# Attention on eight cores: the value matmuls of a step in two groups of 256 queries

## The diff under test

The order of a step is now: key scores 0, tile, key scores 1, values 0, tile, tile, values 1, tile. The values of a step are two calls of four matmuls each, over 256 queries instead of 512; their weights are the same 128 x 32 and are loaded for both. Both calls write to the same bank. The waits stand before the first call, the count that releases the exponentials' buffer behind the second. The accumulation is started by the first call of the first step of a pass.

```diff
@@ -2414,7 +2414,7 @@
 TQ = HALF // P
 UNITS = HG * TQ * 2
 STEP_UNITS = UNITS // TB
-STEP_ORDER = (("keys", 0), "tile", ("keys", 1), "tile", "values", "tile", "tile")
+STEP_ORDER = (("keys", 0), "tile", ("keys", 1), ("values", 0), "tile", "tile", ("values", 1), "tile")
 OUT_STEP = 2
 
 
@@ -2694,19 +2694,22 @@
                                           q_st[rows, s, r, q * HALF:(q + 1) * HALF], start=True, stop=True)
                 mm.then_inc(st_mm.sem, 1)
 
-            def values(step):
+            def values(step, r):
                 h, t = step // TB, step % TB
 
-                if t == 0:
-                    if h % 2 == 0:
-                        pe.wait_ge(*v_copied.upto(h // 2 + 1))
-                    if h:
-                        pe.wait_ge(*ot_ready.upto(h))
-                pe.wait_ge(*exped.upto(2 * step + 2))
+                if r == 0:
+                    if t == 0:
+                        if h % 2 == 0:
+                            pe.wait_ge(*v_copied.upto(h // 2 + 1))
+                        if h:
+                            pe.wait_ge(*ot_ready.upto(h))
+                    pe.wait_ge(*exped.upto(2 * step + 2))
+                cols = slice(r * HALF // 2, (r + 1) * HALF // 2)
                 for j in range(HG):
-                    mm = nc.tensor.matmul(m.ps[32 * j:32 * j + 32, PV_BANK:PV_BANK + HALF], v_st[:, h // 2 % 2, t, j, :],
-                                          prob[:, step % SLOTS, j, :], start=(t == 0), stop=(t == TB - 1))
-                mm.then_inc(pv_mm.sem, 1)
+                    mm = nc.tensor.matmul(m.ps[32 * j:32 * j + 32, PV_BANK + cols.start:PV_BANK + cols.stop], v_st[:, h // 2 % 2, t, j, :],
+                                          prob[:, step % SLOTS, j, cols], start=(t == 0 and r == 0), stop=(t == TB - 1 and r == 1))
+                if r:
+                    mm.then_inc(pv_mm.sem, 1)
 
             def turn_outputs(h, bank):
                 pe.wait_ge(*ot_ready.upto(h + 1))
@@ -2737,14 +2740,14 @@
                     if what == "tile":
                         if tiles:
                             fill(tiles.pop(0))
-                    elif what == "values":
-                        if step:
-                            values(step - 1)
-                    else:
+                    elif what[0] == "keys":
                         key_scores(step, what[1])
+                    elif step:
+                        values(step - 1, what[1])
                 for x in tiles:
                     fill(x)
-            values(steps - 1)
+            for r in range(2):
+                values(steps - 1, r)
             keep_warm(nc, m, 2, WARM_END)
             fill(("out", NH - 1))
 
```

## The program it belongs to

```python
# layer 1 (layer 2 computes the same from quantized products)
qkv = (h @ Wqkv + bqkv).reshape(B, L, 3, H, HD)      # L = 1024, H = 16, HD = 16
q, k, v = jnp.moveaxis(qkv, 2, 0)
attn = jnp.einsum('blhd,bmhd->bhlm', q, k) * HD ** (-0.5)
attn = jax.nn.softmax(attn, axis=-1)
out = jnp.einsum('bhlm,bmhd->blhd', attn, v).reshape(B, L, D)
```

## Where the time went without the edit

| | before |
|---|---|
| median of 3 runs | 962.61 us |
| the profiled execution, its own time | 960.79 us |
| span of its slowest core | 959.2 us |
| busy share of the span: PE, DVE, ACT | 71%, 71%, 57% |
| maxima (L2760): VectorE busy, count, mean | 296.9 us, 472, 684 ns |
| exponentials (L2833): ScalarE busy, count, mean | 247.4 us, 256, 1022 ns |
| row scores (L2671): TensorE busy, count, mean | 158.9 us, 512, 411 ns |
| value matmuls (L2707): TensorE busy, records, mean | 137.2 us, 1024, 608 ns |
| key scores (L2693): TensorE busy, count, mean | 106.3 us, 512, 382 ns |
| busy from 400 to 440 us: PE, DVE, ACT | 37.41, 37.52, 30.63 us |
| busy from 480 to 500 us: PE, DVE, ACT | 16.65, 1.26, 16.27 us |

### One profiled run, no edit

How to read it: one execution, slowest core, us unless ns; L and a number is a source line. 1 busy time by engine, 2 the same in 40 slices (tenths; PEclk the granted TensorE clock), 3 DMA queues, 4 the chain that set the end, 5 groups by cost and what they waited for, 6 DMA issues and landing times. The chain is left out here.

```text
span 959.2 us, 14376 instructions; the slowest of 8 cores (952.9 to 959.2 us)
## 1 busy us (share of the span) xinstructions
PE 680.3 (71%) x4084; PEld 321.0 (33%) x4084; DVE 681.0 (71%) x1361; ACT 543.6 (57%) x676; POOL 255.7 (27%) x240
## 2 busy tenths in 40 slices
PE   1232673336677989999875896698999988466885
PEld 0121332213443522222223385352222222434564
DVE  3676657879876799999606468679999970787623
ACT  4777762146634378777671633446777777345332
POOL 1122326345533004000001644300350000245343
PEclk9997785567976999999996897689999999868898
DMA  8994000040033101000001303310100000031000
GB/s 253 335 302 158 0 1 1 1 142 1 0 111 95 34 1 35 1 2 1 1 1 25 119 1 105 111 34 1 35 1 1 2 1 1 8 135 39 1 2 12
DMA packets 18460, 50.63 MB, mean 53 GB/s; under 512 B 3904, under 2 KB 10957, under 8 KB 15950
## 3 DMA queue, kind: packets, MB, share of 16 engines
q1 hardware_dynamic: 18384, 49.71, 16.2%
HBM read 45.16 MB, written 4.47 MB: 52 GB/s over the span
## 5 line engine op out<-in xcount | busy, mean ns | idle before, releaser
L2760 DVE TENSOR_REDUCE arena<-ps 128x1 f32<-128x512 f32 x472 | 296.9, 684 | 39.5 <-PE ps L2671 28.3
L2833 ACT ACTIVATE arena<-ps 128x1024 f32<-128x1024 f32 x256 | 247.4, 1022 | 76.1 <-PE ps L2693 75.5
L2671 PE MATMUL ps<-arena 48*128 48x512 bf16 x512 | 158.9, 411 | 31.2 <-DVE arena L2760 17.4
L2707 PE MATMUL ps<-arena 128*32 128x512 f32 x1024 | 137.2, 608 | 1.9 <-ACT arena L2833 1.4
L2693 PE MATMUL ps<-arena 49*128 49x512 bf16 x512 | 106.3, 382 | 4.9 <-ACT arena L2833 3.9
L2671 PEld LDWEIGHTS ps<-arena 48*128 48x128 bf16 x512 | 40.2, 96 | 200.6 <-issue 197.6
L2004 POOL TENSOR_TENSOR arena<-arena,neghalf 128x4 f32<-128x4 f32 (+1 forms) x12 | 16.6, 1382 | 255.0 <-DVE arena L1967 117.1
L2138 PE MATMUL ps<-arena,w 128*128 128x512 bf16 (+1 forms) x244 | 62.3, 420 | 16.6 <-DVE arena L2130 15.1
L2633 POOL COPY arena<-arena 128x64 f32<-128x64 f32 x64 | 11.6, 236 | 187.4 <-PE ps L2707 187.1
L1399 PE MATMUL ps<-ident,arena 128*128 128x128 f32 x108 | 20.8, 353 | 48.2 <-DVE arena L1295 19.7
L1781 PE MATMUL ps<-ident,arena 128*128 128x128 f32 x160 | 26.5, 320 | 36.5 <-ACT arena L1895 10.4
(11 more groups left out here) (390 smaller groups left out, 1173.5 us busy)
## 6 DMA issues: line engine op xcount, KB each, us to landing
arena<-in_ada_w SPq DMA_DIRECT2D x6, 1536.0 KB, 23.4
arena<-in_w SPq DMA_DIRECT2D x7, 1024.0 KB, 11.1
arena<-qk SPq DMA_DIRECT2D x72, 64.0 KB, 2.2
qk<-arena SPq DMA_DIRECT2D x16, 256.0 KB, 2.3
arena<-in_cond_w SPq DMA_DIRECT2D x1, 3584.0 KB, 14.1
arena<-in_w SPq DMA_DIRECT2D x3, 768.0 KB, 8.4
arena<-in_w SPq DMA_DIRECT2D x1, 2048.0 KB, 23.8
arena<-in_ada_w SPq DMA_DIRECT2D x1, 1792.0 KB, 10.4
```

Source lines behind the costliest of these rows:

```text
L2671: return nc.tensor.matmul(m.ps[:, bank:bank + BANK], q_st[rows, s, j // 2, q * P:(q + 1) * P], k_st[rows, s, j // 2, half * BANK:(half + 1 ...
L2707: mm = nc.tensor.matmul(m.ps[32 * j:32 * j + 32, PV_BANK:PV_BANK + HALF], v_st[:, h // 2 % 2, t, j, :], prob[:, step % SLOTS, j, :], start ...
L2760: nc.vector.tensor_reduce(maxes[:, h % 2, col, half:half + 1], m.ps[:, bank:bank + BANK], AX.X, ALU.max).then_inc(maxed.sem, 1)
L2833: nc.scalar.activation(prob[:, step % SLOTS, 2 * r:2 * r + 2, :].rearrange("p j n -> p (j n)"), m.ps[:, (2 + 2 * r) * BANK:(4 + 2 * r) * B ...
```

## Timing with the edit

Faster: a run takes 0.85% less time than it did.

The kernel with the change takes 954.66 us against 963.0 us for the kernel before on the same chip: a ratio of 0.9915, 95% interval 0.9898 to 0.9931. It is faster by about 8 us, where 5 us slower was forecast. One of the four runs of the changed kernel took 990.77 us, with one die in a slower state at a lower granted clock, and the ratio leaves it out; the other three have a median of 954.35 us.

A forecast was written before the change was run, and what follows sets the result against it. The prediction took VectorE to set the pace in attention, with TensorE nearly as full. It added 4.5 us for turns and 2 us for last steps to 962.6, giving 969, shaded to 968 us; range 959.5 to 975 us.

The forecast's parts named there:

- VectorE sets the pace, 0.65 us each: Attention stages: sixteen row maxima take 10.38 us, VectorE idles about half a microsecond in eight steps; spread wins at most 6 us.
- In ordinary steps the 0.25 us absorbs this: Ordinary attention steps: TensorE's visible 0.25 us wait for VectorE takes up the 0.15 us of a second value run.
- TensorE pays 0.15 us more a step: Value matmuls: one run of eight records becomes two, each with about 0.15 us that doesn't shrink with its columns.
- The turn of the maxima costs 0.35 us in eight steps: Steps turning outputs or maxima: next row score some 0.3 us later, VectorE starves; 0.35 us per eight steps, 4.5 us in all.
- The last steps cost 1 us a stage: Last twelve or so steps of each stage, no row scores left: 0.15 us lands once in two steps, 2 us in all.
- Faster if the overhead of a run hides: Attention turns and outputs: overhead hides under neighbours, VectorE's idle time shrinks 0.3 us a stretch, 959 us; chance of faster 0.17.

## Afterwards

### Why the prediction was wrong

**The main cause.** The kernel took 954.66 us against 963.0 because a mutual wait went away. In the kernel before an ordinary attention step took 2.63 us, because TensorE and VectorE waited for each other through a ring of three PSUM banks: a row score waited for its bank (maximum and release 0.84 us), the value matmuls stood behind that row score (0.30 us later, 1.00 us long), and the next row score and the start of its maximum came behind them (0.49 us). Two value groups of 0.57 us with two row scores between them take the 1.00 us run out of this chain. The step then falls to about what VectorE needs, 4 x 0.60 us: ordinary steps took 2.39 to 2.56 us, and TensorE's waits for VectorE before row scores, 6.7 us between 340 and 465 us, were gone. Splitting the values without row scores between them left the time at 963.99 us against 963.46. Moving the unsplit values one row score ahead lengthened the chain to 2.85 us and the kernel to 993.25 us.

**"VectorE sets the pace, 0.65 us each": the step that failed.** The prediction took VectorE to be full but for half a microsecond in eight steps, and of that it credited the spread of the value matmuls with about 1 us in the whole kernel. It divided the length of a long row of maxima by their number and took the result for VectorE's own speed. The bare distance of two maxima is 0.60 us, seen where four follow each other in 2.48 us. The other 0.05 us was a wait of 0.23 us once in four maxima. From this came the bound that an even spread could win only that half microsecond of idle time, which the timeline printed, some 6 us over all passes; the kernel won 8. With half of the value columns left out eight steps took 20.5 us at the full clock, where 0.65 us for each maximum would have kept them above 21.4 (21.87 less the half microsecond of idle time). With the whole change an ordinary step alone won up to 0.24 us, the first eight steps of a stage 0.83 us, and with both groups ahead of the transpose in the one step that turns the maxima eight steps won 0.87 us.

**"In ordinary steps the 0.25 us absorbs this."** The trace of before shows TensorE waiting 0.25 us for VectorE once in an ordinary step, and the prediction let this wait absorb the cost of a second value group. It was read as slack of TensorE. It was one half of a mutual wait. Both engines waited once in every ordinary step. With the long run cut in two TensorE had no such wait left, and VectorE's maxima were 0.604 us apart.

**TensorE pays 0.15 us more a step.** Right: 2 x 0.57 = 1.14 us against 1.00. It cost little, since in the ordinary steps the maxima then followed each other at 0.604 us, next to VectorE's bare 0.60.

**The turn of the maxima costs 0.35 us in eight steps.** Right in mechanism and size for this step. Once in eight steps a transpose turns the maxima; it stood behind the whole value group and now stands ahead of the second one. The two steps around it took 3.02 + 2.79 = 5.81 us after and 3.19 + 2.28 = 5.47 us before, 0.34 us more. TensorE stood before the transpose while VectorE still worked on the maxima that it needed. With both groups put ahead of the transpose in that step alone VectorE's idle time behind it fell from 0.81 to 0.27 us, and the kernel took 952.24 us. For the steps that turn the outputs, which the prediction counted with these, it was wrong: such a step and the one behind it took 3.32 + 2.42 = 5.74 us after and 3.57 + 2.29 = 5.86 us before.

**The last steps cost 1 us a stage.** Wrong. No row scores are left there, so nothing stands between the two groups, and they stream as one: sixteen records in 1.07 us. From the start of the first of the last eight steps to the start of the last it was 14.37 us after and 14.35 us before.

**"Faster if the overhead of a run hides", 959 us.** The prediction gave this way out a chance of 0.17. The overhead did not hide where row scores stand between the groups (1.14 us against 1.00), and the kernel came out faster all the same, by more than this allowed.

**The sum.** The first pass of a stage (eight steps) has five row scores in several steps; it fell from 24.73 to 23.90 us (3.24 to 3.03 us a step), 1.7 us over both stages. The five following passes of each stage went from about 21.87 to 21.44 us, 4 us in all with the loss at the turns already taken off. The seventh pass, with the last row scores, went from 21.84 to 21.34 us in the first stage and from 21.85 to 20.93 us in the second, 1.4 us together, on the cores that kept the full clock there. This accounts for 7.1 of the 7.3 us. The forecast had 968 us: +4.5 us for the turns, +2 us for the last steps and nothing for the ordinary ones. The first term was real but is outweighed, the second wasn't there, and the third, the largest, was put at nothing: it is a gain of about 10.5 us (an estimate: the 7.1 us, and 0.34 us lost at the turn in each of the ten middle passes).

### What to carry to other kernels

Before calling an engine full, take the distance of two of its instructions from a stretch where nothing holds it, and compare it with the mean distance elsewhere; a row of merged instructions hides waits that are shorter than the tail of a record. When two engines wait for each other once in every iteration, follow the buffer slot round: sum one reduction, its release, the work that stands behind the slot's next user in program order, and the way back, and see whether the sum is the iteration. A long run that stands in such a chain is worth cutting up even at a cost on its own engine, but its parts should not be put behind an instruction that waits for something late, as the transpose of the maxima.

### What the runs showed that was not expected

- Two adjacent groups of value matmuls over 256 queries take as long as one over 512 (1.07 us from the first record to the last end). A group by itself takes 0.57 us, so 0.14 us belongs to each stretch of value matmuls and not to each group.
- With half of the value columns left out TensorE was granted the clock level of 1.2 GHz (0.50) for stretches of 15 us and more, on seven of eight cores in the first attention stage and on six in the second, and an ordinary step took 3.08 us in place of 2.4. The full work had the 2.4 GHz level (1.00) there. One core kept 1.00 through the first 139 us of the stage on the same work, so the lower level was made likely and not certain. "TensorE: Matmul & The Clock Gate" of the Trainium skill, section What's actually happening, says that the lower clock is the default and that activity lifts it; this run is in line with that, as less streamed work brought the lower clock.
- Behind the 1.9 us in which TensorE waits for the last maxima of a stage, some cores were granted the lower clock for 3 to 7 us and others not, in the kernel before and in every variant with the full work. In the kernel before, the seventh pass took 21.84 us at the full clock and 22.93 to 23.79 us with such a stretch. A comparison of small changes there has to sort the cores by their clock first.
